# Turning the first blocks between the steps of the opening layer, and forty transposes of the identity at the start

**Profiler page.** One profiled execution on the slowest core, in us unless ns is written; L12 is line 12 of the kernel. 1 busy time (PEld: TensorE's weight loads), 2 busy tenths in 40 slices (PEclk: granted clock), 3 DMA queues, 4 the chain that ended last, 5 costly groups with the idle time before them and its releaser, 6 DMA issues.

```text
span 1298.0 us, 20046 instructions
## 1 busy us (share of the span) xinstructions
PE 1257.3 (97%) x8313; PEld 1082.3 (83%) x8313; DVE 843.3 (65%) x697; ACT 830.0 (64%) x746; POOL 114.8 (9%) x110
## 2 busy tenths in 40 slices
PE   5999999999999999999999689999999999999998
PEld 5999999999999999999984367888888888888776
DVE  4214444444444444444435899999988788999997
ACT  2356666666666666666652587787777667777885
POOL 1400000000000000000001132233222200000000
PEclk9999999999999999999999899999999999999999
DMA  6599999999999999999967599999999899999996
GB/s 180 190 415 397 317 321 323 316 321 323 319 323 323 328 323 321 324 322 322 322 241 264 187 392 386 401 395 386 378 372 356 331 363 354 408 412 419 420 421 239
DMA packets 106188, 436.78 MB, mean 336 GB/s; under 512 B 14668, under 2 KB 14708, under 8 KB 66164
## 3 DMA queue, kind: packets, MB, share of 16 engines
q1 hardware_dynamic: 105360, 434.45, 91.3%
q0 software_dynamic: 384, 1.05, 0.2%
q10 hardware_dynamic: 356, 0.02, 0.0%
HBM read 328.01 MB, written 107.48 MB: 335 GB/s over the span
## 4 chain that ended last, share of the span: by engine, by line
PE 90%; DVE 6%; ACT 2%; issue 1%; DMA 0%; DVEq 0%; ACTq 0%
PE t_acc L781 21%; PE psT L779 14%; PE acc L804 7%; PE accs L887 7%; PE accs L889 7%; PE accs L888 7%; PE accs L884 6%; PE acc L805 6%; PE accs L885 6%; DVE loB L700 5%; PE acc L802 3%; PE t_acc L838 1%; PE fin L910 1%; ACT hiB L521 1%; PE hcb L816 1%
## 5 line engine op out<-in xcount | busy, mean ns | idle before, releaser
L700 DVE TENSOR_TENSOR loB<-blkT,hiB 128x2048 fp32r<-128x2048 f32 x210 | 480.3, 2343 | 27.5 <-ACT hiB L521 27.2
L781 PEld LDWEIGHTS t_acc<-evec,nat 128*128 128x128 f32 x3200 | 465.4, 196 | 16.1
L781 PE MATMUL t_acc<-evec,nat 128*128 128x64 f32 x3200 | 470.9, 250 | 0.0
L779 PE MATMUL psT<-ident,nat 128*128 128x128 f32 x1600 | 448.6, 280 | 0.0
L631 DVE TENSOR_TENSOR loA<-aT,hiA 128x1024 fp32r<-128x1024 f32 x180 | 220.7, 1226 | 331.8 <-ACT hiA L461 331.8
L521 ACT ACTIVATE hiB<-blkT 128x2048 fp32r<-128x2048 f32 x210 | 391.6, 1911 | 22.2 <-PE accs L889 20.4
L454 ACT ACTIVATE aT<-psT 128x1024 f32<-128x1024 f32 x200 | 205.5, 1028 | 256.8 <-PE psT L779 256.8
L779 PEld LDWEIGHTS psT<-ident,nat 128*128 128x128 f32 x1600 | 308.4, 193 | 8.6
L884 PE MATMUL accs<-hiB,vw 128*128 128x512 f32 x440 | 182.0, 414 | 17.5 <-DVE loB L700 14.6
L461 ACT ACTIVATE hiA<-aT 128x1024 fp32r<-128x1024 f32 x180 | 188.9, 1049 | 0.0
L885 PE MATMUL accs<-loB,vw 128*128 128x512 f32 x440 | 175.0, 398 | 0.0
(11 more groups left out here) (103 smaller groups left out, 672.4 us busy)
## 6 DMA issues: line engine op xcount, KB each, us to landing
blkT<-scr SPq DMA_DIRECT2D x210, 1024.0 KB, 7.4
nat<-in_adj SPq DMA_DIRECT2D x100, 1024.0 KB, 9.2
scr<-aT SPq DMA_DIRECT2D x100, 1024.0 KB, 10.8
xin<-in_x SPq DMA_DIRECT2D x5, 256.0 KB, 5.0
pscr<-xin SPq DMA_DIRECT2D x1, 1280.0 KB, 12.9
part<-pscr SPq DMA_DIRECT2D x1, 1280.0 KB, 9.4
result<-outacc POOLq DMA_DIRECT2D x8, 128.0 KB, 6.1
result<-outacc SPq DMA_DIRECT2D x2, 128.0 KB, 2.0
```

Source lines behind the costliest of these rows:

```text
L700: v.tensor_tensor(loB[:, slot, :, :], blkT[:, slot, :, :], f32(hiB[:, (n + 1) % HB, :, :]), ALU.subtract).then_inc(b_lo, 1)
L779: turned_tile = tp(psT[:, 2 * (u % 2) + kk, m * P:(m + 1) * P], nat[:, s % NAT, m, k * P:(k + 1) * P], ident[:, :])
L781: last = mm(t_of[J % 2][:, k, :], nat[:, s % NAT, m, k * P:(k + 1) * P], evec[:, i * TB + m, :], start=i == 0 and k == 0 and m == 0, stop= ...
```

**Old kernel.**

| | before |
|---|---|
| median of 3 runs | 1301.71 us (1299.61 to 1302.87) |
| the profiled execution | 1299.84 us, span 1298.0 us |
| busy PE / PEld | 1257.3 us (97%) / 1082.3 us (83%) |
| busy DVE / ACT / POOL | 843.3 us (65%) / 830.0 us (64%) / 114.8 us (9%) |
| chain that ended last | PE 90%, DVE 6%, ACT 2%, issue 1% |
| HBM | 335 GB/s over the span |

**Task.**

```python
h = jnp.maximum(_layernorm(x, axis=-1), 0.0)
# layer 0; h_u and h_i are the rows of users (2048) and of items (3072)
u = par_u[0] * par_u[1] * (diag_u[:, None] * h_u @ W_u) + h_u
i = par_i[0] * par_i[1] * (diag_i[:, None] * h_i @ W_i) + h_i
e = jnp.concatenate([u, i], axis=0)
g = adj @ (adj.T @ e)
x = x + layernorm(g) * ln_gamma + ln_beta + h
# layer 1: a polynomial of degree three in adj
h = jnp.maximum(_layernorm(x, axis=-1), 0.0)
T1 = adj @ h; T2 = 2 * (adj @ T1) - h; T3 = 2 * (adj @ T2) - T1
out = x + h @ W[0] + T1 @ W[1] + T2 @ W[2] + T3 @ W[3] + bias
```

**Change tried.** TensorE first makes forty transposes of the identity into two banks of `psT` that nothing has used yet. Pairs of the first column, which before came in one run of two after the third octet and one of eighteen after the fifth, are put between the transposes and the products of the octets; pairs 0 and 1, whose products need `evec`, are split, so that their transposes come before it is ready and their products after the second octet. ScalarE's order follows that, and its root comes ahead of the next square. The parameters `pd` are made ahead of the first octet's variance on VectorE (they wait for a transpose that now stands behind the forty). The loads of `x`, of the two weights and of the first four blocks are interleaved.

```diff
--- before.py
+++ after.py
@@ -28,6 +28,7 @@
 NAT = 4
 HA = 3
 LAG = NB
+WARM = 40
 MID = 2 * (NBLK + 2)
 B0 = 2 * (NBLK + LAG)
 HB = 4
@@ -281,11 +282,8 @@
 
         @block.sync
         def _(sp):
-            for o in range(NO):
+            def load_x(o):
                 sp.dma_start(xin[:, octet(o), :], x_v[:, octet(o), :]).then_inc(x_in[o], 16)
-
-            sp.dma_start(w_ui[:, 0, :], W_u).then_inc(w_in, 16)
-            sp.dma_start(w_ui[:, 1, :], W_i).then_inc(w_in, 16)
 
             def load_a(s):
                 J, i = divmod(s, NB)
@@ -296,8 +294,17 @@
                 slot = (RING - 1 + n) % RING
                 sp.dma_start(blkT[:, slot, :, :], scr[j, r]).then_inc(blk_in[slot], 16)
 
-            for s in range(NAT):
-                load_a(s)
+            load_x(0)
+            load_x(1)
+            sp.dma_start(w_ui[:, 0, :], W_u).then_inc(w_in, 16)
+            sp.dma_start(w_ui[:, 1, :], W_i).then_inc(w_in, 16)
+            load_a(0)
+            load_x(2)
+            load_a(1)
+            load_x(3)
+            load_x(4)
+            load_a(2)
+            load_a(3)
             sp.dma_start(wk[0:D, :, :], weight.rearrange("k i o -> i k o")).then_inc(wk_in, 16)
             sp.dma_start(wk[D:P, :, :], weight.rearrange("k i o -> i k o")).then_inc(wk_in, 16)
             for n, v in enumerate((gamma, beta, bias)):
@@ -460,26 +467,36 @@
                     act.wait_ge(strip_used, p - HA + 1)
                 a.activation(hiA[:, p % HA, :, :], aT[:, s % SLOTS, 2 * h:2 * h + 2, :], ACT.Copy).then_inc(hi_ready, 1)
 
+            def square(o):
+                act.wait_ge(xc_ready, o + 1)
+                if o:
+                    act.wait_ge(var8, o)
+                a.activation(sq8[:, :, :], xc8[:, o % 2, :, :], ACT.Square).then_inc(sq_ready, 1)
+
+            def root(o):
+                act.wait_ge(var8, o + 1)
+                a.activation(sd8[:, o % 2, :], v8[:, o % 2, :], ACT.Sqrt, bias=eps[:, :],
+                             scale=1.0 / D).then_inc(std8, 1)
+
             act.wait_ge(consts, 1)
-            for st in range(NO + 2):
-                o = st - 1
-                if 0 <= o < NO:
-                    act.wait_ge(var8, o + 1)
-                    a.activation(sd8[:, o % 2, :], v8[:, o % 2, :], ACT.Sqrt, bias=eps[:, :],
-                                 scale=1.0 / D).then_inc(std8, 1)
-                o = st
-                if o < NO:
-                    act.wait_ge(xc_ready, o + 1)
-                    if o:
-                        act.wait_ge(var8, o)
-                    a.activation(sq8[:, :, :], xc8[:, o % 2, :, :], ACT.Square).then_inc(sq_ready, 1)
-                o = st - 1
-                if 0 <= o < NO:
-                    act.wait_ge(h0_t, o + 1)
-                    if o >= 2:
-                        act.wait_ge(h0_w, o - 1)
-                    a.activation(hT[:, o % 2, :], turned_ps.rearrange("p a b -> p (a b)"), ACT.Copy).then_inc(h0_tc, 1)
-            for u in range(2 * NB):
+            square(0)
+            root(0)
+            square(1)
+            for o in range(NO):
+                if o + 1 < NO:
+                    root(o + 1)
+                if o + 2 < NO:
+                    square(o + 2)
+                act.wait_ge(h0_t, o + 1)
+                if o >= 2:
+                    act.wait_ge(h0_w, o - 1)
+                a.activation(hT[:, o % 2, :], turned_ps.rearrange("p a b -> p (a b)"), ACT.Copy).then_inc(h0_tc, 1)
+                if o < 2:
+                    turn_copy(o)
+                else:
+                    turn_copy(2 * o - 2)
+                    turn_copy(2 * o - 1)
+            for u in range(2 * NO - 2, 2 * NB):
                 turn_copy(u)
 
             def mid_act(u):
@@ -601,22 +618,22 @@
                 v.tensor_tensor(tmpw[:, :, :], w_ps.rearrange("p (m d) -> p m d", d=D),
                                 pd[:, octet(o)].unsqueeze(2).to_broadcast([P, OCT, D]), ALU.mult).then_inc(w_scaled, 1)
 
-            for st in range(NO + 2):
+            a1(0)
+            dve.wait_ge(par_in, 16 * 4)
+            v.tensor_tensor(par_p[:, :], par[:, :, 0], par[:, :, 1], ALU.mult).then_inc(par_ready, 1)
+            dve.wait_ge(par_ready, 1)
+            dve.wait_ge(pd_t, 1)
+            nu = NU // P
+            for n, t in enumerate((slice(0, nu), slice(nu, NT))):
+                v.tensor_scalar(pd[:, t], pd_row[:, t], par_p[:, n:n + 1], None, ALU.mult).then_inc(pd_ready, 1)
+            dve.wait_ge(pd_ready, 2)
+            for st in range(1, NO + 2):
                 if 0 <= st - 1 < NO:
                     a2(st - 1)
                 if st < NO:
                     a1(st)
                 if 0 <= st - 1 < NO:
                     a3(st - 1)
-                if st == 1:
-                    dve.wait_ge(par_in, 16 * 4)
-                    v.tensor_tensor(par_p[:, :], par[:, :, 0], par[:, :, 1], ALU.mult).then_inc(par_ready, 1)
-                    dve.wait_ge(par_ready, 1)
-                    dve.wait_ge(pd_t, 1)
-                    nu = NU // P
-                    for n, t in enumerate((slice(0, nu), slice(nu, NT))):
-                        v.tensor_scalar(pd[:, t], pd_row[:, t], par_p[:, n:n + 1], None, ALU.mult).then_inc(pd_ready, 1)
-                    dve.wait_ge(pd_ready, 2)
                 if 0 <= st - 2 < NO:
                     a4(st - 2)
             for o in range(NO):
@@ -760,14 +777,14 @@
         def _(pe):
             mm, tp = nc.tensor.matmul, nc.tensor.transpose
 
-            def turn_pair_a(u):
+            def turn_pair_a(u, do_turn=True, do_t=True):
                 s, h = divmod(u, 2)
                 J, i = divmod(s, NB)
                 if h == 0:
                     pe.wait_ge(nat_in[s % NAT], 16 * (s // NAT + 1))
-                if u >= 2:
+                if u >= 2 and do_turn:
                     pe.wait_ge(turned, u - 1)
-                if J == 0 and i % 2 == 0:
+                if J == 0 and i % 2 == 0 and do_t:
                     pe.wait_ge(e_ready, i // 2 + 1)
                 if i == 0 and h == 0 and J:
                     pe.wait_ge(e_ready, NO)
@@ -776,12 +793,16 @@
                 for kk in range(2):
                     k = 2 * h + kk
                     for m in range(TB):
-                        turned_tile = tp(psT[:, 2 * (u % 2) + kk, m * P:(m + 1) * P],
-                                         nat[:, s % NAT, m, k * P:(k + 1) * P], ident[:, :])
-                        last = mm(t_of[J % 2][:, k, :], nat[:, s % NAT, m, k * P:(k + 1) * P], evec[:, i * TB + m, :],
-                                  start=i == 0 and k == 0 and m == 0, stop=i == NB - 1 and k == m == TB - 1)
-                turned_tile.then_inc(transposed, 1)
-                last.then_inc(nat_used, 1)
+                        if do_turn:
+                            turned_tile = tp(psT[:, 2 * (u % 2) + kk, m * P:(m + 1) * P],
+                                             nat[:, s % NAT, m, k * P:(k + 1) * P], ident[:, :])
+                        if do_t:
+                            last = mm(t_of[J % 2][:, k, :], nat[:, s % NAT, m, k * P:(k + 1) * P], evec[:, i * TB + m, :],
+                                      start=i == 0 and k == 0 and m == 0, stop=i == NB - 1 and k == m == TB - 1)
+                if do_turn:
+                    turned_tile.then_inc(transposed, 1)
+                if do_t:
+                    last.then_inc(nat_used, 1)
 
             def products_a(p):
                 s, h = divmod(p, 2)
@@ -816,32 +837,44 @@
                     last = mm(hcb[:, i % 2, m, :], hacc[:, c:c + P], RC[:, :], start=True, stop=True)
                 last.then_inc(h_row, 1)
 
+            def h0_turn(o):
+                pe.wait_ge(h0_ready, o + 1)
+                if o:
+                    pe.wait_ge(h0_tc, o)
+                for m in range(OCT):
+                    last = tp(turned_ps[:, m // 4, m % 4 * P:(m % 4 + 1) * P], h0[:, o * OCT + m, :], ident[:, :])
+                last.then_inc(h0_t, 1)
+
+            def h0_weigh(o):
+                pe.wait_ge(h0_tc, o + 1)
+                if o:
+                    pe.wait_ge(w_scaled, o)
+                w = w_ui[:, 0 if o * OCT * P < NU else 1, :]
+                for m in range(OCT):
+                    last = mm(w_ps[:, m * D:(m + 1) * D], hT[:, o % 2, m * P:(m + 1) * P], w, start=True, stop=True)
+                last.then_inc(h0_w, 1)
+
             pe.wait_ge(consts, 2)
-            for st in range(NO + 2):
-                o = st - 1
-                if 0 <= o < NO:
-                    pe.wait_ge(h0_ready, o + 1)
-                    if o:
-                        pe.wait_ge(h0_tc, o)
-                    for m in range(OCT):
-                        last = tp(turned_ps[:, m // 4, m % 4 * P:(m % 4 + 1) * P], h0[:, o * OCT + m, :], ident[:, :])
-                    last.then_inc(h0_t, 1)
-                    if o == 0:
-                        pe.wait_ge(par_in, 16 * 4)
```

(34 more changed lines are left out.)

**Outcome.** The kernel now needs 0.53% less time.

The changed kernel takes 1293.79 us (median of 6 runs, 1293.60 to 1294.52) against 1300.81 us for the kernel before (6 runs, 1299.53 to 1302.87): a ratio of 0.9947, with a 95% interval of 0.9934 to 0.9959. It is faster by 7.0 us. The two profiled executions lie closer together, 1299.84 us before and 1294.52 us after, with spans of 1298.0 and 1292.7 us.

A forecast was written before the change was run, and what follows sets the result against it. TensorE was taken to bound the kernel nearly throughout, with only the head changing: 90 - 4 (waits) - 9 (slow work) + 5 (late start), about 82 us, 8 or 9 us less. Forecast 1293 us, range 1288.5 to 1299.

The forecast's parts named there:

- It gets shorter in the head, and that arrives at the end: Head, up to the first column's last pair: whatever it gets shorter, 8 or 9 us, arrives at the end unchanged.
- The waits filled: 4 us off: Octets in the head: pairs fill TensorE's waits for ScalarE and VectorE, some 5.5 us, taking off about 4 us.
- The first octet slips from 10 to 15 us: Ahead of the first octet: VectorE waits for the diagonals' transpose behind the forty, so the octet slips about 5 us.
- Most of the slow work will run fast: 8 to 10 us off: Head: TensorE, busy from the start, runs most of some 13 us of slow work fast, 8 to 10 us off.
- The sum: Head, to the first column's end: 90 - 4 - 9 + 5, about 82 us, 8 or 9 us less than before.
- The rival of the prediction: Head: late start and longer lowered clock outweigh the waits filled, about 1306 us; slower by over 0.3% given 0.05.

**Why the prediction was right in direction and amount, and where its sum was wrong.**

**What makes the kernel faster: the pairs between the octets' steps.** An octet is eight 128-row tiles of `x`, and a pair is the transposes and products of half a block of the matrix. The change puts pairs of the first column of blocks into the time in which TensorE waited for the other engines between an octet's transposes and its products. With everything else of the change kept but the pairs put back behind the octets and the forty transposes of the identity left out, the kernel took 1305.94 us; with the pairs in place and the forty left out, 1293.91 us; with the whole change, 1293.79 us; before, 1300.81 us. So on top of the new orders the placement is worth 12 us. Without it the new orders (of the loads, of the parameters `pd` on VectorE, of ScalarE's roots and squares) lose some 5 us: TensorE waits 9.4 us for the turned octets in place of 5.4, as ScalarE's copy stands behind the square of the octet two ahead and no longer behind that of the next, and the clock is low for ten microseconds from 48 us on in place of 3.4. The 12 and the 5 are not two separate shares of the result, since the pairs also fill waits that the new orders make. The forty transposes add nothing that can be measured; added alone to the kernel before they gave 1300.22 us, a ratio of 0.9990 (0.9981 to 1.0000).

**The pairs save in two ways.** The two kernels without the forty start their first octets at 10.8 and 11.0 us, and the last copy of the first column starts at 96.23 us without the placement and at 82.87 us with it. Of these 13.4 us, 6.6 are waits for the turned octets (2.8 us in place of 9.4). The other 7 or so are less work at the slow rate: with the pairs in place the steps are fast from 14.7 to 20.6 us and from 34.2 us on, without them they are slow until 41 us and again from 48 to 58. That the placement brings this is shown; what in it the clock answers to is not.

**"It gets shorter in the head, and that arrives at the end": right.** The last copy of the first column starts at 83.71 us in place of 88.86, and the span is 5.3 us shorter. Later stages take the same time: in every trace of these kernels the span is 1209.0 to 1209.1 us longer than the time of that copy. The head is what lies ahead of it.

**"The waits filled: 4 us off": 2.6 us.** TensorE waited 2.8 us for the turned octets in place of 5.4. The last three octets, which are surrounded by pairs, no longer wait; the first two still do, for 1.6 and 1.2 us, since ScalarE's copy comes behind a chain of steps on VectorE and ScalarE, five of them for the second octet. The prediction put nothing down for ScalarE's new order.

**"The first octet slips from 10 to 15 us": to 13.03 us.** The mechanism was as told: VectorE waits for the diagonals' transpose behind the forty. Their length was mis-sized. They took 7.37 us, not 9, because part of them ran at the fast rate already (12 counted in each 2 us until 8 us, then 14 in 1.6 us). Without the forty the first octet still starts at 10.99 us.

**"Most of the slow work will run fast: 8 to 10 us off": the step that failed, about 5.5 us.** By the rows before, slow steps cost 12 us: three octets at 1.89 and 3.67 us in place of 1.06 and 2.00 (7.5 us), twelve transposes with their products at a distance of 0.53 us in place of 0.29 (2.9), and the stretch from 46.8 to 50.3 us (1.6). After, they cost about 6.5 us: the steps of octets 0 to 2 and of two pairs together 3.2 us over their fast time, and the split pairs' products 7.09 us, which at the ratio of 0.29 to 0.53 would be some 3.8 at the full clock (an estimate: no trace has them there). The early start of work was taken as enough to keep the fast rate. It was not: the granted clock fell at 18 us, and again at 25 us for ten microseconds of unbroken work. The forty had no net part in what was saved. Without them the steps ran at the fast rate from 14.7 to 20.6 us by themselves, and added alone to the kernel before they gave one fast set of eight transposes, and the clock fell near 12 us.

**The sum.** Of 8 or 9 us in the prediction's sum, 5.5 + 2.6 - 2.8 = 5.3 us is what the rows give, and 5.15 us what the last copy shows. The medians differ by 7.0 us, with an interval of 5.3 to 8.6 us worked out from the ratio, so the two profiled executions show the least of it: that before took 1299.84 us, 1.0 us under its median, and that after was the slowest of its six. All three terms were mis-sized: the sum counted some 3.5 us too much saved in slow work, 1.4 too much in waits, and 2.2 too much lost in the late start. That the measured 1293.79 us lies so near the predicted 1293 is in part luck: these errors partly cancel, and the medians lie further apart than the two traces.

**The rival of the prediction** was a longer stretch of lowered clock that outweighs the rest. The stretch came, 13.6 us at 0.50 in two falls in place of 3.4, but it took the place of octets that were slow before as well, so that it only cut the gain.

**Why more transposes do not help.** With TensorE's first three waits filled with further transposes the steps ran at the fast rate until 24.6 us, and yet the last copy came only half a microsecond earlier, at 83.21 us, and the kernel took 1295.15 us, no less than the 1293.79 of the change. There are two reasons. The second octet's products still waited for the chain that follows the first octet's products, 4.3 us however fast TensorE was: it was 4.3 us in all five kernels with ScalarE's new order, two of which had TensorE at the slow rate there. In the kernel before, also at the slow rate, it was 3.0 us. And the clock then fell in the next stretch of full work. With 160 transposes in place of forty the fall came in the wait behind them and lasted until 52 us, and the kernel took 1311.04 us (one execution).

**Idle stretches and the clock.** With 160 transposes TensorE worked at the fast rate from 8 us to the end of the unbroken work at 22.7 us, and the clock fell in the idle 3.4 us behind it. The Trainium skill ("TensorE: Matmul & The Clock Gate", section "Why this matters for your kernels") advises against idle gaps between bursts of matmuls, since one idle stretch brings the half rate back; this trace agrees. With the waits filled no wait from 2 us on was longer than 1.52 us, and the clock fell all the same at 24.6 us, as it did in the kernel before at 46.8 us behind waits of 1.1 us. So in this kernel keeping to that advice was not enough.

**What stays open.** No run shows what decides between a fall and none. In the kernel with filled waits it fell at 24.6 us while TensorE was busy for 20 of the 22.6 us since 2 us, and from 36 us on, with pairs around the last octets and no wait at all, it did not fall. Nor is it settled how much of the 5 us of the other orders belongs to each of the three: they were not tried apart. The median of the kernel before lies 1.0 us above its profiled execution, and no trace shows where.

**What to carry to other kernels.**

Put independent work into an engine's waits before trying to make its clock fast: here the work moved into the waits was worth 12 us on top of orders that by themselves lost 5, about half of it in waits and half in work that no longer ran slow, and transposes made only to wake TensorE were worth nothing. Where steps follow one another over several engines, measure the chain from the end of one to the start of the next; if it is the same at either clock, a faster clock there buys nothing. And when a new order comes with changes to another engine's order, run the second without the first: here it cost 5 us. The copy that TensorE waits for, put ahead of the square, is the next thing to try; no run here has it.

**What the runs showed of the hardware.**

- The return from a clock of 0.50 was short in some places and long in others. It came after 3.4 us in the change (18.0 to 21.4 us) and in the kernel before (46.8 to 50.3). It came much later elsewhere, with TensorE working without a pause for 10 us before it in the kernel with the forty alone (from 25.7 to 35.8 us), 12 us in the one with filled waits (22.7 to 34.8, the last 10 of them at 0.50) and some 14.5 us in the one with 160 transposes (37.6 to 52.2). No run shows what decides between the two. At the very start the first transposes were at the fast rate after 3 to 6 us of work (12 counted in 2 us, then 20).
- The same forty transposes, started at 2.04 us each time, took 7.37, 7.23 and 6.06 us in three kernels, one execution each. The Trainium skill ("TensorE: Matmul & The Clock Gate", section "What's actually happening") says that the number of slow matmuls at the start varies from run to run; the three durations agree with that.
- The column of the granted clock stood at 1.00 over all slow steps ahead of the first fall, in every kernel here. The durations have to be read beside it.
